# Expert weights copied in DRAM into dense blocks during the GLU stage, mixed in 128x1024 blocks, with the last group summed in PSUM

### What does this kernel compute?

```python
h = jax.nn.relu(jnp.einsum('bsh,oh->bso', x, gate_w1) + gate_b1)
g = jnp.einsum('bso,eo->bse', h, gate_w2) + gate_b2
g = g.mean(axis=1)
mW1 = W1 + jnp.einsum('be,efh->bfh', g, TW1)
mb1 = b1 + g @ Tb1
mW2 = W2 + jnp.einsum('be,ehf->bhf', g, TW2)
mb2 = b2 + g @ Tb2
u = jax.nn.gelu(jnp.einsum('bsh,bfh->bsf', x, mW1) + mb1[:, None, :])
out = jnp.einsum('bsf,bhf->bsh', u, mW2) + mb2[:, None, :]
...
x = x + _layernorm(_L0_ffn_ref(_layernorm(x, axis=-1), ...), axis=-1)
```

### Which lines change?

Three things change together.

In the GLU stage, behind each load of `x`, the SP queue issues two copies from DRAM to DRAM of 512 KB each, 128 in all: the experts' weights go from their own layout into scratch tensors in which a 256x512 piece lies as 128 rows of 4 KB, contiguous.

In the FFN stage, SP waits for all copies and then loads these blocks, 128x1024, through a ring of five. VectorE mixes 128x1024 at a time, 128 adds in place of 256, each waiting for the one before. The low parts of the weights are made by VectorE and no longer by GpSimd.

In the last group, TensorE first copies the running sum `o_t` into the PSUM banks with a product by the identity, and the group's product is summed onto it there. Statistics are read from PSUM, ScalarE normalises, and the final additions of `x` alternate between GpSimd and VectorE.

```diff
+PC = D
+FGROUPS = F // PC
...
+                def relay(i, weight):
+                    g, e, a = i // (2 * E), i // 2 % E, i % 2
+                    if weight == 0:
+                        given, of = TW1T[e][a * 2 * P:(a + 1) * 2 * P, g * PC:(g + 1) * PC], s.tw1
+                    else:
+                        given, of = TW2T[e][g * PC + a * 2 * P:g * PC + (a + 1) * 2 * P, :], s.tw2
+                    sp.dma_start(of[g, a, e].rearrange("p (b c) -> p b c", b=2),
+                                 given.rearrange("(b p) c -> p b c", p=P)).then_inc(s.relaid, 16)
+
                 for n in range(KD, CH + 6):
                     if n < CH:
                         load_y(n)
                     if n >= 6:
                         load_x(n - 6)
+                        for weight in range(2):
+                            relay(n - 6, weight)
...
         TPG = PC // P
         assert TPG == KD
-        PAIRS = GROUPS * 2 * KD // 2
-        RING = 10
+        PIECES = GROUPS * 4
+        RING = 5
         HALVES = OWN // BT
         m1_hi, m1_lo = sb("m1_hi", [P, 2, KD, PC], F32R), sb("m1_lo", [P, 2, KD, PC], F32R)
...
+        expert, base_w, mixed = sb("expert", [P, RING, 2 * PC]), sb("base_w", [P, 2 * PC]), sb("mixed", [P, 2, 2 * PC])
         h_f, x2_t = sb("h_f", [P, 2, BT]), sb("x2_own", [P, 2, D])
         g_mean = sb("g_mean", [P, KD])
...
         ADD_AT = {(0, 6): (0,), (0, 7): (1,), (1, 1): (2,), (1, 3): (3,), (1, 4): (4,), (1, 6): (5,), (2, 0): (6,), (2, 1): (7,)}
-        assert UNITS == 8 and OWN_CH == 8 and PAIRS == 4 * GROUPS
+        assert UNITS == 8 and OWN_CH == 8 and PIECES == 4 * GROUPS
 
         with nc.Block() as block:
             @block.sync
             def _(sp):
-                for p in range(PAIRS):
-                    W, TW = ((W1T, TW1T), (W2T, TW2T))[piece(2 * p)[0]]
-                    for r in range(2):
-
-                        if p:
-                            sp.wait_ge(added, add_number(p - 1, 0, r) + 1)
-                        sp.dma_start(base_w[:, r], rows_of(W, 2 * p + r)).then_inc(base_loaded[r], 16)
+                sp.wait_ge(s.relaid, 16 * 4 * GROUPS * E)
+                for p in range(PIECES):
+
+                    if p:
+                        sp.wait_ge(added, add_number(p - 1, 0) + 1)
+                    sp.dma_start(base_w[:, :].rearrange("p (b c) -> p b c", b=2), base_of(p)).then_inc(base_loaded, 16)
                     for e in range(E):
-                        for r in range(2):
-                            a = add_number(p, e, r)
-
-                            if a >= RING:
-                                sp.wait_ge(added, a - RING + 1)
-                            sp.dma_start(expert[:, a % RING], rows_of(TW[e], 2 * p + r)).then_inc(expert_loaded[a % RING], 16)
+                        a = add_number(p, e)
+
+                        if a >= RING:
+                            sp.wait_ge(added, a - RING + 1)
+                        sp.dma_start(expert[:, a % RING], expert_of(p, e)).then_inc(expert_loaded[a % RING], 16)
                 for j in range(OWN_CH):
-                    sp.wait_ge(fin_ready, j + 1)
+                    sp.wait_ge((fin_even, fin_odd)[j % 2], j // 2 + 1)
                     sp.dma_start(out[j * P:(j + 1) * P, :], o_t[:, j]).then_inc(fin_saved, 16)
                 sp.wait_ge(fin_saved, 16 * OWN_CH)
 
...
-                    pe.wait_ge(lo_mixed, (2 * g + 1) * KD)
+                    pe.wait_ge(lo_mixed, 4 * g + 2)
                     for i in range(UNITS):
...
                 pe.wait_ge(acc_ready, g * OWN_CH)
+                of_hidden = (2, 3)
+                late_last = sorted(range(OWN_CH), key=lambda j: j in of_hidden)
+                for j in late_last:
+                    if j == of_hidden[0]:
+                        pe.wait_ge(h_ready, (g + 1) * UNITS)
+                    nc.tensor.matmul(banks[:, j], s.ident[:, :], o_t[:, j], start=True, stop=False)
                 for t in range(TPG):
                     pe.wait_ge(h_lo_ready, g * UNITS + (t + 1) * HALVES)
-                    if t < TPG - 2:
-                        pe.wait_ge(lo_mixed, (2 * g + 1) * KD + t + 1)
-                    else:
-                        pe.wait_ge(lo_last, t - TPG + 3)
-
-                    of_hidden = (2, 3)
-                    for j in sorted(range(OWN_CH), key=lambda j: t == 0 and j in of_hidden):
-                        if t == 0 and j == of_hidden[0]:
-                            pe.wait_ge(h_ready, (g + 1) * UNITS)
+                    pe.wait_ge(lo_mixed, 4 * g + 3 + t // 2)
+                    for j in range(OWN_CH):
                         toks = slice(j * P, (j + 1) * P)
                         last = three_pass(nc, banks[:, j], 1, lambda _: (h_hi[:, t, toks], h_lo[:, t, toks]),
                                           lambda _: (m2_hi[:, g % 2, t], m2_lo[:, g % 2, t]),
-                                          first=(t == 0), last=(t == TPG - 1))
+                                          first=False, last=(t == TPG - 1))
                         if t == TPG - 1:
                             last.then_inc(outer_done, 1)
 
...
                 def high_weights(p):
-                    for n in (2 * p, 2 * p + 1):
-                        weight, g, _k = piece(n)
-                        act.wait_ge(added, add_number(p, E - 1, n % 2) + 1)
-
-                        if g >= 2:
-                            act.wait_ge((inner_done, outer_done)[weight], (g - 1) * 8)
-                        nc.scalar.activation(place((m1_hi, m2_hi), n), mixed[:, n % 4], ACT.Copy).then_inc(hi_mixed, 1)
+                    weight, g, _a = piece(p)
+                    act.wait_ge(added, add_number(p, E - 1) + 1)
+
+                    if g >= 2:
+                        act.wait_ge((inner_done, outer_done)[weight], (g - 1) * 8)
+                    nc.scalar.activation(place((m1_hi, m2_hi), p), mixed[:, p % 2], ACT.Copy).then_inc(hi_mixed, 1)
+
+                def normalise_out(j):
+
...
                             hidden(g * UNITS + i)
                     high_weights(p)
+                for j in range(OWN_CH):
+                    normalise_out(j)
 
...
                     dve.wait_ge(bias_loaded, 16 * 4)
                     nc.vector.tensor_tensor(mb2[:, :], small[:, 0:D], mb2[:, :], ALU.add).then_inc(bias_step, 1)
 
-                def low_last(p):
-                    for n in (2 * p, 2 * p + 1):
-                        dve.wait_ge(hi_mixed, n + 1)
-                        nc.vector.tensor_tensor(place((m1_lo, m2_lo), n), mixed[:, n % 4],
-                                                place((m1_hi, m2_hi), n).bitcast(F32), ALU.subtract).then_inc(lo_last, 1)
+                def low_weights(p):
+                    dve.wait_ge(hi_mixed, p + 1)
+                    nc.vector.tensor_tensor(place((m1_lo, m2_lo), p), mixed[:, p % 2],
+                                            place((m1_hi, m2_hi), p).bitcast(F32), ALU.subtract).then_inc(lo_mixed, 1)
 
                 def add_outputs(g, j):
                     n = g * OWN_CH + j
...
-                    of = op[:, n % 4] if g < GROUPS - 1 else banks[:, j]
-                    nc.vector.tensor_tensor(o_t[:, j], of, o_t[:, j] if g else mb2[:, :],
+                    nc.vector.tensor_tensor(o_t[:, j], op[:, n % 4], o_t[:, j] if g else mb2[:, :],
                                             ALU.add).then_inc(acc_ready, 1)
 
-                for p in range(PAIRS):
+                for p in range(PIECES):
...
                     for e in range(E):
-                        for r in range(2):
-                            a = add_number(p, e, r)
-                            n = 2 * p + r
-                            dve.wait_ge(expert_loaded[a % RING], 16 * (a // RING) + 16)
-                            if e == 0:
-                                dve.wait_ge(base_loaded[r], 16 * p + 16)
-
-                                if p >= 2:
-                                    dve.wait_ge(lo_mixed, n - 3)
-                            else:
-                                dve.wait_ge(added, a - 1)
-                            nc.vector.scalar_tensor_tensor(mixed[:, n % 4], expert[:, a % RING], gate[:, e:e + 1],
-                                                           base_w[:, r] if e == 0 else mixed[:, n % 4],
-                                                           ALU.mult, ALU.add).then_inc(added, 1)
+                        a = add_number(p, e)
+                        dve.wait_ge(expert_loaded[a % RING], 16 * (a // RING) + 16)
+                        if e == 0:
+                            dve.wait_ge(base_loaded, 16 * p + 16)
+
+                            if p >= 2:
+                                dve.wait_ge(lo_mixed, p - 1)
+                        else:
+                            dve.wait_ge(added, a)
+                        nc.vector.scalar_tensor_tensor(mixed[:, p % 2], expert[:, a % RING], gate[:, e:e + 1],
```

(107 more changed lines are left out.)

### What did one profiled run look like?

The page is one execution under the profiler, slowest core; times in us unless marked ns, Lnnn a source line. Parts: engine busy times, 40 slices in busy tenths (PEclk is TensorE's granted clock), DMA queues, the critical chain, the costliest instruction groups (busy, mean ns, idle before and its releaser), DMA issues. The chain is left out here.

```text
span 2118.2 us, 29454 instructions; the slowest of 8 cores (2069.0 to 2118.2 us)
## 1 busy us (share of the span) xinstructions
PE 1715.5 (81%) x9579; PEld 1326.4 (63%) x9579; DVE 1419.9 (67%) x3329; ACT 1028.1 (49%) x2020; POOL 759.4 (36%) x954
## 2 busy tenths in 40 slices
PE   4996778944989899958999999999999952765666
PEld 3875556733766665646777777777777731554444
DVE  5887881499949492036667677776666637876867
ACT  5886665945989976753333333333333211220211
POOL 1334443254424251004333444433334411331525
PEclk9997769976999955559999999999999975887788
DMA  3225554223867688862111111111110019999992
GB/s 86 76 74 121 130 131 114 86 71 79 191 163 193 163 186 177 188 197 69 40 41 40 42 51 49 51 49 40 41 35 21 11 33 200 231 245 180 248 252 87
DMA packets 245720, 237.54 MB, mean 112 GB/s; under 512 B 19064, under 2 KB 180088, under 8 KB 245568
## 3 DMA queue, kind: packets, MB, share of 16 engines
q1 hardware_dynamic: 207344, 215.02, 41.0%
q10 hardware_dynamic: 37072, 18.28, 3.1%
q0 software_dynamic: 1152, 2.36, 0.5%
HBM read 199.42 MB, written 36.17 MB: 111 GB/s over the span
## 5 line engine op out<-in xcount | busy, mean ns | idle before, releaser
L1348 POOL TENSOR_TENSOR rstdc<-varc,minus_half 128x1 f32<-128x1 f32 x192 | 153.3, 798 | 523.9 <-DVE varc L1212 523.9
L853 ACT ACTIVATE carry<-states 32x126 f32<-32x126 f32 x512 | 222.6, 435 | 56.1 <-POOL states L954 49.0
L1685 DVE SCALAR_TENSOR_TENSOR mixed<-expert,gate,mixed 128x512 f32<-128x512 f32 x224 | 194.8, 915 | 52.9 <-DMA expert<-in_TW1T 52.2
L67 PE MATMUL zp<-g_hi,gw_hi 128*128 128x512 f32 x512 | 207.2, 405 | 21.4 <-DVE gw_lo L1311 21.4
L775 PE MATMUL yp<-pg_out,carry 128*128 128x128 f32 x512 | 166.7, 419 | 64.8 <-ACT carry L853 64.8
L67 PE MATMUL zp<-g_hi,gw_lo 128*128 128x512 f32 x512 | 203.2, 397 | 0.0
L67 PE MATMUL zp<-g_lo,gw_hi 128*128 128x512 f32 x512 | 203.1, 397 | 0.0
L775 PEld LDWEIGHTS yp<-pg_out,carry 128*128 128x128 f32 x512 | 103.7, 253 | 118.5 <-ACT carry L853 65.8
L770 PE MATMUL yp<-taps,u 128*64 128x128 f32 x1024 | 166.9, 415 | 0.0
L1157 ACT ACTIVATE hp<-hp,gate_bias 128x512 f32<-128x512 f32 x64 | 42.4, 663 | 254.6 <-PE hp L67 254.6
L911 DVE TENSOR_TENSOR scan_a<-scan_same,states 128x64 f32<-128x64 f32 x248 | 75.1, 303 | 123.1 <-ACT states L809 114.7
(11 more groups left out here) (229 smaller groups left out, 4682.7 us busy)
## 6 DMA issues: line engine op xcount, KB each, us to landing
taps<-kernel_d SPq DMA_DIRECT2D x128, 256.0 KB, 4.7
expert<-in_TW1T SPq DMA_DIRECT2D x128, 256.0 KB, 11.0
expert<-in_TW2T SPq DMA_DIRECT2D x128, 256.0 KB, 7.0
x_t<-in_x_rev SPq DMA_DIRECT2D x64, 256.0 KB, 2.8
pg_in<-powers_d SPq DMA_DIRECT2D x128, 128.0 KB, 3.7
pg_out<-powers_d SPq DMA_DIRECT2D x128, 128.0 KB, 3.3
y_d<-y_s ACTq DMA_DIRECT2D x64, 256.0 KB, 3.5
y_t<-y_d SPq DMA_DIRECT2D x64, 256.0 KB, 3.3
```

The source lines that it names most:

```text
L67: done = nc.tensor.matmul(out_, a, b, start=(first and k == 0 and m == 0), stop=(last and k == pairs - 1 and m == 2))
L853: last = nc.scalar.activation(carry[to:to + N, n % CR, :, q // 2, q % 2, 1:CH], states[N * q:N * q + N, b % XR, 1:CH, m, g:g + PAIR].rearr ...
L1348: nc.gpsimd.tensor_tensor(rstdc[:, which, i], varc[:, which, i], s.minus_half[:, :], ALU.pow).then_inc(root[which], 1)
L1685: nc.vector.scalar_tensor_tensor(mixed[:, n % 4], expert[:, a % RING], gate[:, e:e + 1], base_w[:, r] if e == 0 else mixed[:, n % 4], ALU. ...
```

### What were the times without the change?

| what | us |
|---|---|
| device time, median of 3 runs (lowest, highest) | 2138.54 (2128.95, 2201.12) |
| span of the profiled execution, slowest core | 2118.2 |
| spans of the eight cores | 2069.0 to 2118.2 |
| PE busy | 1715.5 (81%) |
| DVE busy | 1419.9 (67%) |
| ACT busy | 1028.1 (49%) |
| POOL busy | 759.4 (36%) |
| data moved by DMA | 237.54 MB, mean 112 GB/s |

### Faster or slower?

Change in run time: -3.2%.

The changed kernel takes 2052.43 us (median; 2050.51 to 2060.65). The ratio to the kernel before is 0.9684, with a 95% interval of 0.9633 to 0.9734: about 3.2% faster. Some executions are slower as a whole, with the cores of one die or both at a lower granted clock, and the ratio is taken over the others, so it is not the quotient of 2052.43 and the median of 2138.54 us before. The span of its profiled execution is 2051.3 us on the slowest core, against 2118.2; the cores now span 2029.8 to 2051.3, against 2069.0 to 2118.2.

What follows compares the result with a forecast made beforehand. The prediction held the FFN stage bound by the weight stream, then VectorE, and the GLU stage by TensorE. From 2138.54 us, 60 less in the mixing, 8 less at the end and 8 more for late loads gave 2078 us, range 2045 to 2160.

Steps and rivals of the forecast that it cites:

- the main cause: FFN stage: dense blocks bring a TW1 stretch from 47 us towards 32 us, 15 us in each of four groups.
- the ending: End of the last group: eight adds and eight normalisations leave VectorE's serial work, put at 8 us less.
- 60 us less in the mixing of the expert weights: FFN stage, first add to last: about 275 us against 335.
- 8 us more in the GLU stage: GLU stage: most of the copying hides in idle DMA time, with 8 us lost to late loads.
- VectorE then sets the pace: FFN mixing with dense blocks: VectorE becomes the limit, about 275 us, of which 128 wide adds at most 191 us.
- the low halves: FFN mixing: low parts of the weights moved from GpSimd to VectorE, estimated at 22 us of VectorE's time.
- other work: FFN mixing: VectorE's work besides adds and low halves, estimated at 30 us.
- the gaps: FFN mixing: idle time on VectorE between adds that now depend on each other, estimated at 10 us.
- The copies ride on idle DMA time: GLU stage: 67 MB of copies mostly hide, 98 GB/s a block beside the 43 moved today; 8 us lost.
- The feared other side: GLU stage: copies at 90 GB/s stretch it by some 220 us, kernel 2300 us; slower by over 2%: chance 0.18.

### Why was the prediction right on the main cause and missed on the ending?

The forecast was 2078 us, 60 us less in the mixing of the expert weights, 8 us less at the end and 8 us more in the GLU stage; measured were 2052.43 us and a ratio of 0.9684 (0.9633 to 0.9734), within the stated range of 2045 to 2160. The net change was forecast well, 60 us against 67 in the profiled spans, but partly by luck, since two terms missed in opposite directions on the slowest core: the mixing became 76 us shorter from the first add to the end of the last (334.4 to 258.7 us), 16 us more than forecast, and from there to the end of the span it took 39.0 us against 35.3, 4 us longer in place of 8 us shorter. Most of the 26 us between forecast and time is the starting figure: the forecast set out from the median of 2138.54 us, and by the ratio the kernel before stands at 2119 us (2052.43 / 0.9684).

The main cause is the one forecast: copied into contiguous blocks, the first-layer weights (TW1) arrive at 300 to 315 GB/s where strided rows of 2 KB out of 8 KB arrived at 178 GB/s. The stretch in which one group's TW1 pieces come in fell from 47 us to 31 to 32. Two runs show it from both sides. With the copies left out of the changed kernel, and all else kept, the ratio to the kernel before was 0.9987 (0.9923 to 1.005) and a TW1 stretch took 46 to 48 us again, at 215 to 223 GB/s. With the copies alone added to the kernel before, the ratio was 0.9787 (0.9729 to 0.9845). Dense blocks read in rows of 2 KB came in at 299 GB/s against 303 in rows of 4 KB, and the second-layer weights (TW2), contiguous without any copy, at 294 to 318 GB/s in the kernel before, so it is the stride that was slow, and neither the length of a row nor the tensor read. The Trainium skill ("DMA: Bandwidth & Descriptors", section Latency and other measured facts) advises laying tiles out contiguously where rows lie a large power of two apart, with figures for 512 KiB and more; the trace agrees with the advice at a distance of 8 KB, by the 178 and 300 to 315 GB/s above. The Trainium skill ("HBM Reference", section Specifications (TRN2)) puts a core's share at about 358 GB/s when both cores of a pair stream; here the fastest stretch reached 332 GB/s with all eight cores at work, below that.

*"VectorE then sets the pace"* of the mixing, with 275 us from the first add to the last: the mechanism was near, the size was off. The slowest core took 258.7 us. An add of double width was put at 1.49 us at most and took 1.284 us undisturbed, since one instruction in place of two saves 0.21 us (2 x 0.746 less 1.284). The 128 adds came to 188.7 us where 191 and 20 beside GpSimd's subtractions had been put, the low halves to 21.0 us as estimated (22), and VectorE was busy 235.5 of the 258.7 us, with the DMA engines at a share of 0.86. That leaves 25.8 us of other work (30 estimated) and 23.2 us idle (10 estimated); of the idle time 11.6 us were waits for weights and 0.5 us a wait for the add before, so the gaps were not the ones forecast. Going back to narrow adds lengthened the mixing by 9 us, and giving the low halves back to GpSimd by 10 us, and the stretch from the first add to the end of the span by 7 us each (means of the eight cores); the last pieces are mixed while TensorE still works on the group.

The forecast compared the slowest core's stretches alone. Before, the cores took 291 to 339 us for the mixing, and in the changed kernel 248 to 257 us; with the copies left out it was 279 to 312 us, and with the copies alone added 262 to 277 us. So strided loads also made the cores unequal, and the metric is the slowest core. In the profiles, the core that gains most gains 88 us from the first add to the last and the one that was fastest 38 us.

*"At the end eight adds and eight normalisations leave VectorE's serial work; I put 8 us on that"* failed. The chain behind TensorE did become 7.5 us shorter (25.1 to 17.6 us; from TensorE's very last product to the end, 21.1 to 12.9), but the step left out what TensorE takes over: the product by the identity is 6.87 us, and with the weights arriving early TensorE works through the last group without a gap, so it stands on the path, 48.7 us against 42.8. With the old ending put back into the changed kernel TensorE took 43.97 us and the chain behind it 22.4, and the kernel's ratio was 0.9729 (0.9669 to 0.9789), not distinguishable from the changed one: the new ending brought nothing that can be told from noise.

*The copies ride on idle DMA time, with 8 us lost to late loads* was right in size: the stage took 808.5 us on the slowest core against 801.1, and without the copies it was back at 800 to 803. But the loss is not spread over the stage. In the 500 us from 1100 on TensorE is busy 492.76 us with the copies and 492.94 without. The loss comes at the stage's start, where the copies behind the first six `x` loads, which wait for no buffer, are issued at once: counted from the first weight split, the slowest core's first gate activation, at 1030 us, is 8.8 us later than in the kernel before, and its last is 7.4 us later, so nothing is added on the way. TensorE and the DMA engines there, before and after (stretch, length, busy us of PE, PEld, DVE, ACT, POOL, clock, DMA share, GB/s):

```profile
960.00:980.00 20.00, 19.74 (x86) 15.74 (x85) 9.60 (x18) 8.28 (x14) 4.36 (x4) 1.00 0.00 0
980.00:1000.00 20.00, 11.38 (x46) 9.02 (x45) 18.43 (x41) 4.28 (x7) 15.08 (x14) 0.83 0.33 106
1000.00:1020.00 20.00, 20.00 (x94) 16.27 (x93) 10.59 (x21) 6.53 (x11) 1.97 (x2) 1.00 0.00 0
```

```profile
960.00:980.00 20.00, 17.79 (x70) 14.35 (x71) 8.78 (x17) 9.36 (x16) 0.93 (x1) 0.91 0.89 188
980.00:1000.00 20.00, 12.15 (x52) 9.22 (x50) 15.84 (x36) 4.90 (x9) 15.73 (x15) 0.94 0.92 196
1000.00:1020.00 20.00, 16.55 (x69) 13.60 (x70) 13.68 (x29) 5.53 (x10) 5.65 (x6) 0.80 0.95 207
```

TensorE loses 4.6 us in these 60 us, with the DMA share at 0.89 to 0.95, and the waits of the changed kernel's core from 930 to 1060 us show loads of `y` and `x` behind it (waiting line, what for, us in total, times, longest us):

```profile
ACT g_f L1179 <- DMA y_t<-y_d: 23.5, 4, 9.7
...
DVE stc L1220 <- DMA xc<-in_x: 8.8, 2, 6.0
```

The burst alone does not decide it: on core 0 of the changed kernel the DMA share in the first two of these stretches was 0.89 and 0.91 as well, and TensorE was busy 51.12 us of the 60, as much as the slowest core before.

The feared other side, copies at 90 GB/s that stretch the stage by 220 us, did not come (of these 220 us its own figures, 746 us of copies in a stage of 690, give 56; the rest was not worked out): in the steady stretch all loads and copies together ran at 132 GB/s with a DMA share of 0.49, about half of the engines' time unused.

What stays open: whether the wide adds and the moved low halves bring something without the copies. With the copies left out of the changed kernel, the profile shows the mixing shorter by 11 to 28 us from the first add to the last (fastest and slowest core), and the kernel's time is that of the kernel before within 0.8%. The changed kernel was measured in one session alone, at a ratio of 0.968, and its four variations that keep the dense blocks came to 0.973 to 0.977 in later ones; how much of the difference is theirs is not known. It was also not tried to start the copies later in the GLU stage, which the 7 us at its start suggest.

### What carries over to other kernels?

Where a stage waits for loads, look at GB/s beside the DMA share: engines 94% busy at 178 GB/s are slow, not full, and a contiguous layout may be had for little (here 7 us on the slowest core) if an earlier stage leaves the DMA engines idle. The loss at that stage's start suggests issuing such copies once it runs, not in a burst at its start; no run here shows that. When a stage speeds up, read anew which engine ends it before counting a saving further back: work that moves to an engine with time to spare may find itself on the path.

### What did the runs show of the hardware?

- Strided loads (rows of 2 KB, 8 KB apart) and contiguous loads had nearly the same DMA share, 0.94 and 0.92 to 0.97, at 178 and 300 to 315 GB/s.
- Strided loads made equal cores unequal: 291 to 339 us for the same mixing, 248 to 257 us with dense blocks and wide adds, 262 to 277 us with dense blocks alone.
- Of each two neighbouring cores (0 and 1, 2 and 3, 4 and 5, 6 and 7) one took 807 to 810 us for the GLU stage of the changed kernel, and the other 801 to 803 us, as if without copies. Which of the two it is differed between runs. Why was not tried.
- An add of 128x1024 took 1.284 us alone and up to 2.37 us beside a GpSimd subtraction; all 28 adds of more than 1.4 us on the slowest core ran beside a GpSimd instruction. The Trainium skill ("SBUF — State Buffer", section SBUF: two separate sides) says that a VectorE instruction with two SBUF inputs and a GpSimd instruction that reads SBUF exclude each other from a shared port pair for a whole instruction; the trace agrees: the excess of up to 1.1 us is just below the 1.29 us of GpSimd's shortest h_lo subtraction.

The add of the changed kernel, shortest, median and longest ns:

```profile
L1705 DVE SCALAR_TENSOR_TENSOR mixed<-expert,gate,mixed x112: 1273/1284/2374, 1755.9 to 2011.0; 128x1024 f32<-128x1024 f32 x112
```
